# Placing a graph layer's rows by expert: 256-column products in two parts, and a new order for the last blocks

**Trace summary.** The page is one execution under the profiler, slowest core; times in us unless marked ns, Lnnn a source line. Parts: engine busy times, 40 slices in busy tenths (PEclk is TensorE's granted clock), DMA queues, the critical chain, the costliest instruction groups (busy, mean ns, idle before and its releaser), DMA issues.

```text
span 146.6 us, 2687 instructions
## 1 busy us (share of the span) xinstructions
PE 136.8 (93%) x989; PEld 120.2 (82%) x989; DVE 110.2 (75%) x255; ACT 53.9 (37%) x112; POOL 39.4 (27%) x62
## 2 busy tenths in 40 slices
PE   7999999899998999999989989999999999999920
PEld 7899929678887988788879989999989898989710
DVE  0995999987787905799988364999999989867520
ACT  3253715622178600211222033373728182735000
POOL 7320708000004000225454400003260543522140
PEclk9999999999999999999999999999999999999997
DMA  4999999999930000931212225939798999110001
GB/s 114 260 312 364 236 315 390 386 387 382 378 115 7 0 0 4 420 152 34 61 51 75 62 79 187 337 87 384 276 378 269 401 304 389 52 63 27 4 34 53
DMA packets 14997, 28.70 MB, mean 196 GB/s; under 512 B 1991, under 2 KB 3219, under 8 KB 14852
## 3 DMA queue, kind: packets, MB, share of 16 engines
q1 hardware_dynamic: 13092, 25.80, 51.7%
q0 software_dynamic: 1760, 2.58, 5.7%
q10 hardware_dynamic: 128, 0.10, 0.3%
HBM read 23.78 MB, written 5.51 MB: 200 GB/s over the span
## 4 chain that ended last, share of the span: by engine, by line
PE 72%; DVE 15%; issue 4%; ACT 2%; DMA 2%; POOL 1%; DVEq 0%; POOLq 0%
PE pair L1352 20%; PE pair L1130 8%; PE pair L1178 7%; PE pair L1313 6%; PE pair L1373 5%; PE pair L1375 5%; PE pair L1374 5%; PE pair L1207 3%; PE pair L1098 2%; DVE rows L845 2%; DMA edge_i<-in_src_dram 2%; DVE stats L848 2%; PE pair L1339 2%; PE pair L1050 2%; DVE wexp_xsT L771 1%
## 5 line engine op out<-in xcount | busy, mean ns | idle before, releaser
L1352 PEld LDWEIGHTS pair<-wexp_xsT,w_sb 128*128 128x128 f32 x256 | 29.6, 192 | 1.1 <-issue 0.6
L1352 PE MATMUL pair<-wexp_xsT,w_sb 128*128 128x128 f32 x256 | 29.8, 275 | 0.5 <-DVE flags L925 0.5
L489 POOL DMA_INDIRECT out_dram<-ring_xs x8 | 15.7, 1965 | 43.2 <-DVE ring_xs L972 43.2
L751 DVE TENSOR_TENSOR ring_xs<-iota_b,key_d 125x1260 bf16<-125x1260 bf16 (+3 forms) x32 | 22.6, 759 | 1.5 <-PE pair L1178 1.2
L1207 PE MATMUL pair<-hx,wt_fill 125*125 125x265 f32 (+1 forms) x100 | 23.1, 387 | 0.0
L1207 PEld LDWEIGHTS pair<-hx,wt_fill 125*125 125x125 f32 x100 | 18.4, 188 | 2.9
L909 DVE TENSOR_TENSOR w_lo<-w_sb,w_hi 128x2048 fp32r<-128x2048 f32 x8 | 18.3, 2289 | 2.6 <-ACT w_hi L614 2.6
L1130 PE MATMUL pair<-wg,xnT 128*125 128x256 f32 (+1 forms) x80 | 19.7, 393 | 0.0
L614 ACT CAST w_hi<-w_sb 128x2048 fp32r<-128x2048 f32 x8 | 15.1, 1898 | 12.2 <-PE pair L1375 12.2
L1130 PEld LDWEIGHTS pair<-wg,xnT 128*125 128x125 f32 x80 | 14.4, 188 | 2.5 <-ACT xnT L530 0.2
L1178 PEld LDWEIGHTS pair<-ring_xs 125*126 125x126 bf16 x194 | 12.4, 138 | 1.3 <-DVE hx L784 0.6
(11 more groups left out here) (145 smaller groups left out, 194.9 us busy)
## 6 DMA issues: line engine op xcount, KB each, us to landing
w_sb<-in_L_ffn_W_dram SPq DMA_DIRECT2D x16, 1024.0 KB, 11.2
xs_dram<-wt_fill SPq DMA_DIRECT2D x1, 2068.0 KB, 13.4
ring_xs<-xs_dram SPq DMA_DIRECT2D x8, 258.5 KB, 5.0
ring_xs<-in_L_ffn_b_dram SPq DMA_DIRECT2D x1, 2048.0 KB, 6.9
rows<-in_x_dram SPq DMA_DIRECT2D x5, 224.0 KB, 7.1
wg<-in_L_gnn_W_dram SPq DMA_DIRECT2D x2, 512.0 KB, 6.1
wt_fill<-in_L_gnn_b_w_dram SPq DMA_DIRECT2D x1, 250.0 KB
rows<-in_x_dram SPq DMA_DIRECT2D x1, 130.0 KB
```

What stands on the lines that cost most here:

```text
L489: pool.indirect_dma_start(out=out, out_offset=bass.IndirectOffsetOnAxis(ap=xs[:, e, TOK:TOK + 1].bitcast(U32), axis=0), in_=xs[:, e, 0:D], ...
L751: ins = nc.vector.tensor_tensor(to[:, :, c0:c0 + w].rearrange("p c (w t) -> p c w t", t=2), iota_b[0:CH, i0:i0 + w].rearrange("p (w t) -> ...
L1352: last = nc.tensor.matmul(to, w1_sb[:, e % WBUF, k, f * 128:(f + 1) * 128], xsT[:, e % 2, k, :], start=(k == 0), stop=(k == KB - 1))
```

**Old kernel.**

| what | us |
| --- | --- |
| time, median of 3 runs | 148.41 (148.38 to 148.42) |
| time of the profiled execution | 148.38 |
| its span | 146.6 |
| TensorE, products busy | 136.8 (93%) |
| VectorE busy | 110.2 (75%) |
| ScalarE busy | 53.9 (37%) |
| GpSimd busy | 39.4 (27%) |
| TensorE's share of the chain that ended last | 72% |
| VectorE's share of that chain | 15% |

**Computes.**

```python
def gnn(nodes, edge_index, W, b_w, a, b_a):          # 625 nodes, 20000 edges, D = 512
    h = nodes @ W + b_w
    e = leaky_relu((h @ a[:D])[dst] + (h @ a[D:])[src] + b_a, 0.2)
    w = exp(e)
    alpha = w / segment_sum(w, dst)[dst]
    return segment_sum(alpha[:, None] * h[src], dst)

def ffn(x, Wr, br, W1, b1, W2, b2):                  # 8 experts, 512 -> 512 -> 512
    probs = softmax(x @ Wr + br)
    G, idx = max(probs), argmax(probs)
    eo = relu(x @ W1[e] + b1[e]) @ W2[e] + b2[e]     # for e = idx of the row
    return G[:, None] * eo

x = x + gnn(layernorm(x), edge_index, ...)
x = x + ffn(layernorm(x), ...)
```

**Change tried.** Five things are done together. `place` multiplies by all 256 columns of `hot_near` at once; for block 0 as f32, for blocks 1 to 4 as two products in the type F32R, of a high part `xn_hi` (ScalarE rounds it) and a low part `xn_lo` (GpSimd subtracts it from `xn`). The placed bank pair is now cut by column group and not by expert, so `copy_near` on ScalarE and a copy on VectorE take each expert's half of it. For block 3 the variance comes from a sum of squares on ScalarE instead of VectorE's statistics. `choose(3)` stands behind `add_gnn(4)`. `find_slot` gives the slot for placing first, and the gate and the integer slot for the scatter later (`finish_row`). In the layers VectorE's order of `split_w2`, `scale_x` and `add_b2` is another.

```diff
@@ -132,7 +133,9 @@
         b2_bc = ring_xs[:, NE * ROW:NE * (ROW + D)].rearrange("p (e n) -> p e n", e=NE)
-        hot_near = ring_xs[0:BP, NE * (ROW + D):NE * (ROW + D) + NB * NEAR * CAP].rearrange("p (b n) -> p b n", b=NB)
+        hot_near = over("ring_xs", NE * (ROW + D), "hot_near", [BP, NB, NEAR * CAP])
+        xn_hi = over("wexp_xsT", 0, "xn_hi", [BP, NB, D])
+        xn_lo = over("xn", 0, "xn_lo", [BP, NB, D])
         xs_n, xsT, h1T = (wexp_xsT[:, i * 2 * D:(i + 1) * 2 * D] for i in range(3))
...
@@ -464,7 +474,11 @@
 
-                pool.wait_ge(var_ready, NB + b + 1)
+                if b == SQUARED:
+                    pool.wait_ge(squares2_ready, 1)
+                    link(nc.gpsimd.tensor_scalar(vare[:, 1, b:b + 1], rows[:, b, VAR:VAR + 1], 1.0 / D, EPS, ALU.mult, ALU.add))
+                else:
+                    pool.wait_ge(var_ready, NB + b + (b < SQUARED))
                 link(nc.gpsimd.tensor_tensor(rows[:, b, RSTD:RSTD + 1], vare[:, 1, b:b + 1], minus_half[:, :], ALU.pow))
...
@@ -491,12 +505,27 @@
 
+            def low_row(b):
+
+                pool.wait_ge(xn_hi_ready, b - WHOLE + 1)
+                nc.gpsimd.tensor_tensor(xn_lo[:, b, :], xn[:, b, :], xn_hi[:, b, :].bitcast(F32),
+                                        ALU.subtract).then_inc(xn_lo_ready, 1)
+
             pool.wait_ge(fill_stored, 16)
             inv_std2(0)
-            for b in range(NB):
-                if b + 1 < NB:
-                    inv_std2(b + 1)
-                scatter_rows(0, b)
+            inv_std2(1)
+            scatter_rows(0, 0)
+            low_row(1)
+            inv_std2(2)
+            scatter_rows(0, 1)
+            low_row(2)
+            inv_std2(3)
+            scatter_rows(0, 2)
+            inv_std2(4)
+            low_row(3)
+            low_row(4)
+            scatter_rows(0, 3)
+            scatter_rows(0, 4)
             scatter_out(0)
...
@@ -616,6 +645,17 @@
 
+            def squares_of_row(b):
+
+                act.wait_ge(mean2_ready, 1)
+                nc.scalar.activation(xn[:, b, :], rows[:, b, 0:D], ACT.Square, bias=rows[:, b, MEAN:MEAN + 1], scale=-1.0,
+                                     accum_out=rows[:, b, VAR:VAR + 1]).then_inc(squares2_ready, 1)
+
+            def high_row(b):
+
+                act.wait_ge(xn2_ready, b + 1)
+                nc.scalar.copy(xn_hi[:, b, :], xn[:, b, :]).then_inc(xn_hi_ready, 1)
+
             def normalise_row(b):
...
@@ -629,7 +669,11 @@
             for b in range(NB):
+                if b == SQUARED:
+                    squares_of_row(b)
                 normalise_row(b)
+                if b >= WHOLE:
+                    high_row(b)
                 gate(b)
...
@@ -642,15 +686,16 @@
 
-                def copy_near(i):
-
-                    act.wait_ge(near_placed[i], 1)
-                    nc.scalar.copy(xsT[:, i, :, :],
-                                   near_bank[i][:, :].rearrange("p (k n) -> p k n", k=KB)).then_inc(xsT_ready, 1)
+                def copy_near(e):
+
+                    act.wait_ge(near_placed[0], 1)
+                    nc.scalar.copy(xsT[:, e, 0:2, :], near_bank[0][:, :].rearrange("p (k s n) -> p s k n", k=2, s=2)[:, e, :, :]
+                                   ).then_inc(low_near_copied, 1)
 
                 if static:
-                    copy_near(0)
-                    copy_near(1)
+                    for e in range(NEAR):
+                        copy_near(e)
+                    act.sem_inc(xsT_ready, NEAR)
                 else:
...
@@ -842,11 +887,18 @@
                     halves = rows[:, b, 0:D].rearrange("p (t n) -> p t n", t=2)
-                    nc.vector.scalar_tensor_tensor(halves, pair[0:BP, :, AGG0:AGG0 + HALF], rden, halves, ALU.mult,
-                                                   ALU.add).then_inc(x2_ready, 1)
-                    dve.wait_ge(x2_ready, b + 1)
-                    link(nc.vector.bn_stats(stats[:, 0, :], rows[:, b, 0:D]))
-                    link(nc.vector.bn_aggr(rows[:, b, MEAN:MEAN + 2], stats[:, 0, :]))
+                    if b == SQUARED:
+                        nc.vector.scalar_tensor_tensor(halves, pair[0:BP, :, AGG0:AGG0 + HALF], rden, halves, ALU.mult,
+                                                       ALU.add, accum_out=sum_x2[:, :]).then_inc(x2_ready, 1)
+                        dve.wait_ge(x2_ready, b + 1)
+                        nc.vector.tensor_scalar(rows[:, b, MEAN:MEAN + 1], sum_x2[:, :], 1.0 / D, None,
+                                                ALU.mult).then_inc(mean2_ready, 1)
+                    else:
+                        nc.vector.scalar_tensor_tensor(halves, pair[0:BP, :, AGG0:AGG0 + HALF], rden, halves, ALU.mult,
+                                                       ALU.add).then_inc(x2_ready, 1)
+                        dve.wait_ge(x2_ready, b + 1)
+                        link(nc.vector.bn_stats(stats[:, 0, :], rows[:, b, 0:D]))
+                        link(nc.vector.bn_aggr(rows[:, b, MEAN:MEAN + 2], stats[:, 0, :]))
                 else:
...
@@ -890,18 +944,22 @@
 
-                dve.wait_ge(gates_exp, b + 1)
-                nc.vector.reciprocal(rows[:, b, GATE:GATE + 1], gsum[:, b:b + 1])
                 dve.wait_ge(hot_ready, b + 1)
                 dve.wait_ge(ranks_done, b + 1)
-                link(nc.vector.tensor_tensor_reduce(out=prod[:, b, :], in0=rank_bank[0:BP, b * NE:(b + 1) * NE],
+                link(nc.vector.tensor_tensor_reduce(out=prod[:, b, :], in0=rank_bank[b][0:BP, b * NE:(b + 1) * NE],
                                                     in1=hot[:, b, :], scale=1.0, scalar=BASE, op0=ALU.mult, op1=ALU.add,
                                                     accum_out=rank[:, b:b + 1]))
                 link(nc.vector.tensor_scalar(over[:, b:b + 1], rank[:, b:b + 1], BASE + CAP, FAR, ALU.is_ge, ALU.mult))
+                nc.vector.scalar_tensor_tensor(slot_f[:, b:b + 1], rank[:, b:b + 1], emin[:, b:b + 1], over[:, b:b + 1],
+                                               ALU.add, ALU.add).then_inc(slot_f_ready, 1)
+                place_near(b)
+
+            def finish_row(b):
+
+                dve.wait_ge(gates_exp, b + 1)
+                nc.vector.reciprocal(rows[:, b, GATE:GATE + 1], gsum[:, b:b + 1])
                 nc.vector.scalar_tensor_tensor(slot_i[:, b:b + 1], rank[:, b:b + 1], emin[:, b:b + 1], over[:, b:b + 1],
                                                ALU.add, ALU.add).then_inc(slots_ready, 1)
-                nc.vector.scalar_tensor_tensor(slot_f[:, b:b + 1], rank[:, b:b + 1], emin[:, b:b + 1], over[:, b:b + 1],
-                                               ALU.add, ALU.add).then_inc(slot_f_ready, 1)
 
...
@@ -912,15 +970,21 @@
             dve.wait_ge(base_scaled, 1)
-            for b in range(NB):
+            for b in range(NB - 1):
                 add_gnn(b)
                 if b >= 1:
                     find_slot(b - 1)
-                    place_near(b - 1)
-                choose(b)
+                    finish_row(b - 1)
+                if b < NB - 2:
+                    choose(b)
+            add_gnn(NB - 1)
+            choose(NB - 2)
+            choose(NB - 1)
+            find_slot(NB - 2)
             find_slot(NB - 1)
-            place_near(NB - 1)
             nc.vector.tensor_reduce(novr[:, :], over[:, :], AX_X, ALU.add).then_inc(over_made, 1)
+            finish_row(NB - 2)
+            finish_row(NB - 1)
             dve.wait_ge(over_summed, 1)
...
@@ -975,6 +1039,11 @@
                     dve.sem_inc(xs_n_ready, NEAR)
+                    for e in range(NEAR):
+                        dve.wait_ge(near_placed[1], 1)
+                        nc.vector.tensor_copy(xsT[:, e, 2:4, :],
+                                              near_bank[1][:, :].rearrange("p (k s n) -> p s k n", k=2, s=2)[:, e, :, :]
+                                              ).then_inc(high_near_copied, 1)
                     split_w2(0)
...
@@ -982,16 +1051,17 @@
                     if static and e == 0:
+                        split_w2(1)
                         scale_x(2)
-                        add_b2(0)
+                    elif static and e == 1:
+                        scale_x(3)
+                        for i in range(4):
+                            add_b2(i)
                     elif e + 2 < NE:
                         normalise(e + 2)
-                    if static and e == 1:
-                        add_b2(1)
-                        add_b2(2)
                     if e >= 1:
                         finish(e - 1)
-                    if static and e + 1 < NE:
+                    if static and 1 <= e < NE - 1:
                         split_w2(e + 1)
...
@@ -1279,9 +1349,9 @@
                 pe.wait_ge(hot_ready, b + 1)
-                if b >= 1:
-                    pe.wait_ge(slots_ready, b)
-                to = rank_bank[0:BP, b * NE:(b + 1) * NE]
+                if 1 <= b < NB - 1:
+                    pe.wait_ge(slot_f_ready, b)
```

(72 more changed lines are left out.)

**Outcome.** The kernel now needs 1.5% more time.

The changed kernel takes 150.79 us in the median of four executions (149.61 to 151.37), the kernel before 148.4 us: a ratio of 1.0151, 95% interval 1.0089 to 1.0213. It is slower: the whole interval lies above 1. The profile is that of 150.94 us, span 149.2.

The account below looks back on a forecast made before the run. From 75.6 us to layer 1, TensorE's placing of five row blocks was taken as the bound. Layer 1 starts 3.4 us earlier, late rows hand back about 1.5, some 1.9 remain: 146.5 us, range 145.0 to 148.0.

Parts of the forecast that it names:

- the placing products of blocks 1 to 4 take half the time: TensorE's placing: 256-column two-part products at 0.12 us, 0.93 us a block instead of 1.83, 3.6 us less in all.
- The estimate for GpSimd's subtraction: Low parts on GpSimd: 512 columns at 1.3 to 2 us each, four in line with square roots and scatters.
- The way to be slower that the forecast named: Each GpSimd subtraction takes 3 us, block 4's low part at 86, layer 1 at 87.5, 150 us; slower 0.09.
- Layer 1 should start near 82.8: End of the placing on TensorE: first layer-1 product near 82.8 instead of 86.17, 3.4 us earlier.
- block 4's slot near 81: VectorE, dropping block 3's statistics and some waits, gives block 4's slot for placing near 81.
- a limit that hands back 1.5 us: Expert 2's rows through memory: transpose can start near 92.9, TensorE wants it at 91.4; about 1.5 us handed back.
- The last scatter was put at 84.2 to 84.8 and the loads at 90: GpSimd's last scatter, behind two subtractions and scatter 3, at about 84.2 to 84.8; loads of scattered rows at 90.
- The 2.9 us that the forecast put from the loads to the transpose: Expert 2's rows: an estimated 2.9 us to land and be scaled on VectorE before the transpose.

**Why the prediction was wrong.**

The forecast was 146.5 us, faster; measured were 150.79 us, slower by 1.5%. The main cause of the loss is that the time saved in TensorE's placing products became waits of TensorE, at two places, and each of them alone is enough to lose most of the gain or all of it. First, GpSimd's subtractions hold VectorE's choosing of block 4, TensorE stands for 1.41 us, and its clock falls to half until about 91 us. In the profiled execution this makes up the whole delay: 2.23 us in the first two experts' layer 1 (9.61 instead of 7.38 us) and 0.16 us before it. Second, the loads of the scattered rows start at 92.66 instead of 88.22 us, so that at full clock TensorE waits for them. With that first wait filled by products whose result nobody reads the kernel still took 150.13 us; in the profiled execution the clock was at 1.0 and TensorE waited 2.56 us for expert 2's rows. With the old order of blocks 3 and 4 the loads started at 90.31, but the clock fell again and it took 151.05 us. With the subtractions of blocks 3 and 4 left out, executions took 147.75 to 150.30 us, the lowest with a wait of 2.54 us for the rows. Only with both taken away was there a clear gain: 146.43 us with the wait filled and the loads free of the scatters, 144.87 us without two subtractions and with free loads, some 0.4 to 0.5 us of each being output writes that these two runs drop, as experts 2 to 7 get no rows in them.

Point by point:

- That the placing products of blocks 1 to 4 take half the time was right at full clock: 0.12 us each, as estimated. It was 0.21 us for blocks 3 and 4, at half clock.
- The estimate for GpSimd's subtraction, 1.3 to 2 us, came out just under its lower end: 1.28 us on average. The way to be slower that the forecast named, subtractions of 3 us, did not occur. As an estimate from the Trainium skill, GPSIMD Engine Reference, section "3.1 Elementwise — side-by-side cycle accounting", with about 2.6 cycles an element at the 1.2 GHz of its section "1. Specifications", 512 elements take 1.11 us before what an instruction costs at its start. The trace is near that with its 1.28 us.
- The step that failed is "Layer 1 should start near 82.8", with block 4's slot near 81. It took VectorE and GpSimd as two engines that run beside each other at no cost. Two of VectorE's instructions for block 4 took 1.33 and 0.92 us instead of 0.22 and 0.25, 1.8 us in all; block 4's slot came at 82.50, and layer 1 started at 86.33. Without the two subtractions the slot came at 80.61 and layer 1 started at 82.88, the forecast places, so this one thing was missing there, and what followed from it.
- The forecast had no term for the clock. It treated a wait of TensorE as worth its own length. The 1.41 us wait was followed by some 10 us at half clock, which cost 2.23 us in layer 1 and about 1.4 us in sixteen placing products (0.21 instead of 0.12 us each).
- The loads of the scattered rows were foreseen as a limit that hands back 1.5 us, but too small. The last scatter was put at 84.2 to 84.8 and the loads at 90; they came at 85.66 and 92.66. VectorE gives block 3's integer slot, for the scatter, only after block 4's slot for placing, so both scatters start late, 1.57 us apart; and from the last one's start to the loads it then took 7.0 us instead of 5.5. The 2.9 us that the forecast put from the loads to the transpose are shown by no run; in three traces in which TensorE waited for the rows they were 3.2 to 3.4 us. Without the two subtractions, where layer 1 started as forecast and the last scatter even before its forecast place (83.77), 2.7 of 3.3 us were handed back. With this limit alone the two executions with mean clocks of 0.995 and 0.994 took 147.8 us, 1.3 us more than forecast.

The mean granted clocks of single executions bear out two limits. Of the changed kernel, the execution at 0.992 took 149.61 us, 1.2 us over the kernel before, and those at 0.954 and 0.956 took 150.94 and 151.37: the second limit remains when the first is absent. With the wait filled and the loads still waiting for the scatters, none of fourteen executions had less than 0.981; with the old order of blocks 3 and 4, all four had 0.955 or 0.965. But five of the fourteen were at 0.981 to 0.985 and took 150.77 to 151.28 us, with no trace that shows where the clock fell. Which execution falls into the low clock, and why, stays open.

**What to carry to other kernels.**

When a stage bound by one engine is halved, look at once at the two or three chains that end just behind it, and work each out to its new place: the gain ends at the first that does not move, and a second one may stand right behind. Work put on an engine because it is idle is not free where that engine can hold another one on the critical chain. And a wait of TensorE is not worth only its own length: check in the trace whether the granted clock falls behind it.

**What the runs showed of the hardware that was not expected.**

- A subtraction on GpSimd with two inputs of 512 columns holds some instructions of VectorE until it is done: a tiny one with two tensors from on-chip memory took 1.33 us instead of 0.22, one with a tensor and a per-row scalar 0.92 instead of 0.25, and with the old order of blocks 3 and 4 one with two inputs of a single column 1.44 instead of 0.22. A reduction with one input passed in 0.16 us in the middle of it. The Trainium skill, GPSIMD Engine Reference, section "1. Specifications", says that GpSimd shares its memory interfaces with VectorE, and contends with VectorE's instructions that have two inputs there or run in a two-port mode. The trace agrees for the first kind (1.33 and 1.44 us), and no run here shows the mode of the other one.
- It works the other way too: the last scatter's work on GpSimd took 2.84 us beside VectorE's subtraction of weights and 1.19 us when that subtraction was held back. Yet the rows landed no sooner (7.07 and 6.93 us from its start to the loads).
- Two scatters 1.57 us apart took 6.9 to 7.1 us from the start of the second to the loads, in four traces; 2.7 us apart (the kernel before) or 4.2 us apart (the old order of blocks 3 and 4) it was 5.5 us. That their distance is the reason is likely, and was not tested by itself.
- Waits of 2.5 us in layer 2, in profiled executions with the first wait filled or without two subtractions, were not followed by a lower clock there (1.00 in all windows to 105 us). In the placing the clock fell in the wait of 1.41 us; with the old order of blocks 3 and 4 it fell at about the end of one of 1.38 us, and was still 1.00 after one of 1.72 us before it. The length of a wait alone did not tell.
